# Two layers of cross attention on one core: the opening's order, idle products on the matrix engine, and the places of the second layer's weight loads

## The chip, the cores and the metric

The kernel runs on one core of a Trainium2 chip. A core has five engines that run their own instruction streams and meet only at semaphores: TensorE (PE, the matrix engine; PEld is its loading of stationary operands), VectorE (DVE), ScalarE (ACT), GpSimd (POOL) and SyncE (SP), which here issues every DMA. PE writes its results to PSUM, eight banks here; the other engines copy them to SBUF. The metric is device time in microseconds (us), from the kernel's own runs; a profiled execution gives the trace.

## The reference

Two layers of cross attention, each with its residual, over 32 batches of 256 tokens with 320 channels. Keys and values come from 77 context rows of 512 channels a batch; both layers read the same context. There are 20 heads of 16 channels. The reference also has object, other and image-prompt keys, but the context has 77 rows only, so those slices are empty and add nothing.

```python
def layer(x, ctx, Wq, Wk, Wv, Wo, bo):        # cut to what is computed
    q, k, v = heads(x @ Wq), heads(ctx @ Wk), heads(ctx @ Wv)
    p = softmax(einsum('bhsd,bhld->bhsl', q, k) / sqrt(16))
    return merge(einsum('bhsl,bhld->bhsd', p, v)) @ Wo + bo + x
x = layer(x, ctx, *layer0)                     # x: (32, 256, 320) float32
x = layer(x, ctx, *layer1)                     # ctx: (32, 77, 512) float32
```

## The kernel before

All products are made of single-pass products: each float32 operand is split into a rounded half and the rest (called the low half), and a product is rounded·rounded + rounded·low + low·rounded. So every X, C (context), weight, Q and K exists as a pair: XS[0:3]/XS[3:5], CHI/CLO, QH/QL, KH/KL. ACT mostly makes the rounded half, DVE or POOL subtract it to get the low half.

**Units.** 512 tokens (two batches) are a unit; there are 16 a layer, 32 in all (`NU`), and two units share a context window w of four batches. A unit's work: `Q(u, m)` for m = 0, 1, 2 projects the tokens (m = 2 is the last 64 channels, whose rounded and low columns are summed by `q_half_copy` and `q_sum`); `K(w, m)` and `V(w, t)` project the context; `run(u, k, n, ...)` for k = 0 to 4 (a group of four heads each) does two things at once, the scores of unit u for the softmax (into pA) and the scores of unit n = u + 1, tokens by keys (into pR), from which `maxima(n, k, ...)` on DVE takes each token's maximum; `max_rows(u)` transposes these maxima (ACT copies them to Mt), and the next unit's `run` subtracts them through a product with `neg`, a matrix of −1. `S(u, k)` on ACT is the exponential; `PV(u, k)` multiplies by the values with a column of ones for the sums; `sums`, `natural`, `put_recips` and `spread` on SP rearrange by DMA; `normalise` on POOL multiplies by the reciprocals of the sums; `split_o` splits O; `out(u, m)` is the output projection, two units later (z = u − 2), and DVE's `out` adds bias and residual; `store` writes. An even unit also projects K, V of the next window.

**Order.** Nothing schedules: each engine's list of calls is written out by hand, first the opening (the calls ahead of `for u in range(NU - 1)`), in which units 0 and 1 get their Q, K, V and unit 0 its maxima, then the loop. A call waits for semaphores and holds all that stands behind it on its engine. `take(key, bank, ...)` takes a bank of PSUM and waits for those who read its last content; `run` takes two banks at its start and two at step 10.

**Weights.** Each weight is loaded by SP (`weight_load`), rounded by ACT (`weight_hi`), and its low half made by POOL (`weight_lo`, for Wk of layer 0 DVE). The name's last digit is the layer: Wq0, Wq1. Layer 1's loads are issued in units 10 to 15 through one buffer, `stage`, each after the low half of the one before.

**Queues.** SP issues one DMA after the other and stands at its waits. `load_x(u)` is two DMAs; the second brings the last 64 channels twice, to partitions 0 to 63 and 64 to 127:

```python
sp.dma_start(X32[:, x, 2, :],
             src[256:C, cols].rearrange("(h p) n -> h p n", h=1).broadcast_to([2, 64, N])).then_inc(d_x[x], 16)
```

Places that the prediction speaks of: PE's `K(0, 2, 6)`, `Q(0, 0, 7)`, `max_rows(0, 3)` and `V(1, 0, 1)` in the opening; DVE's `split_first`, the line that converts `neg`, `q_sum(1)`; POOL's `weight_lo("Wq", 0)`, `split_x(1)`, `weight_lo("Wo", 0)`, `split_c(1)`; and SP's loads.

Of the kernel before, what the change touches and what calls it, by code (L numbers as in the profile page):

```python
# [46 lines left out]
def build(nc, a):  # L47
    with ExitStack() as ctx:
# [85 lines left out]
        d_const, d_neg, d_c = (sem(f"d_{n}") for n in ("const", "neg", "c"))  # L134
# [66 lines left out]
        def _(pe):  # L201
# [87 lines left out]
            def project(p, W, S, m, ready=None):  # L289
# [187 lines left out]
            K(0, 2, 6)  # L477
            Q(0, 0, 7)
# [16 lines left out]
            for u in range(NU - 1):  # L495
                n, z, w = u + 1, u - 2, u // 2 + 1
                if u % 2 == 0:
                    run(u, 0, n, 2, 0)
                    K(w, 0, 3)
                    K(w, 1, 1)  # L500
                    Q(u + 1, 1, 2)
                    out(z, 1, 0)
                    run(u, 1, n, 2, 0)
                    out(z, 0, 3)
                    if u < NU - 4:
                        V(w, 2, 0)
# [16 lines left out]
                    out(z, 2, 2)  # L523
# [54 lines left out]
        def _(act):  # L578
# [27 lines left out]
            def K(w, m):  # L606
# [8 lines left out]
                if w == 0:  # L615
                    act.wait_ge(d_const, 48)
# [132 lines left out]
            weight_hi("Wo", 0)  # L749
            Q(1, 0)  # L750
            q_half_copy(1)
            max_rows(0)
            for u in range(NU - 1):
                n, v, z, w = u + 1, u - 1, u - 2, u // 2 + 1
                if u % 2 == 0:
# [3 lines left out]
                    K(w, 1)  # L759
                    Q(u + 1, 1)  # L760
# [752 lines left out]
```

## Time and profile before

| | |
|---|---|
| median of 2 runs | 961.19 us (960.7 to 961.67) |
| profiled execution, its own time | 960.94 us |
| its span, first to last instruction | 959.1 us |
| mean granted clock of PE | 0.977 |
| PE busy | 905.4 us (94%), 12,730 products |
| DVE, ACT, POOL busy | 689.2 (72%), 539.8 (56%), 399.0 (42%) |
| DMA | 112.57 MB, mean 117 GB/s |
| chain that ended last, by engine | PE 39%, DMA 21%, SP's queue 18%, DVE 9% |
| exponentials, L710 | 160 of 1,876 ns on ACT |
| maxima, L950 | 480 reductions of 576 ns (mean) on DVE |

A line of the timeline is: start in us from the span's start, time from the first to the last of a merged group, engine, line of the kernel, operation, output<-inputs, shape, and in brackets the idle time of the engine ahead of it with what released it. A line without brackets did not wait. The clock is given as a share of 2.4 GHz; 0.5 is 1.2 GHz. PE's busy time is not a measure of how well it is used, since products are pipelined.

### The profile page before, as it was taken

The numbers are of one execution on the slowest core, as the hardware profiler recorded it, in microseconds if no ns is written. First come the engines' busy times: TensorE is split into PE (matmuls) and PEld (weight loads), VectorE is DVE, ScalarE is ACT, GpSimd is POOL, SyncE is SP. The second block draws the span as 40 slices with busy tenths as digits, with TensorE's granted clock in tenths as the row PEclk, the third lists the DMA queues.
The fourth block names the chain that finished last, engine by engine and source line by source line (L and its number), as shares of the span: only waits on it lengthen the run. The fifth ranks groups of instructions, "written<-read, shape, count | busy, mean of one in ns | idle before, by whom it ended". The sixth has DMA issues, their size and how long they took to land.

```text
span 959.1 us, 30509 instructions
## 1 busy us (share of the span) xinstructions
PE 905.4 (94%) x12730; PEld 696.4 (73%) x12730; DVE 689.2 (72%) x1223; ACT 539.8 (56%) x547; POOL 399.0 (42%) x227
## 2 busy tenths in 40 slices
PE   6787999999999999999899999999999999999797
PEld 4675777768777776777678777777878777777565
DVE  4755686776868677687677878686786868677456
ACT  3254556555656665565656656555665656656452
POOL 3413353344625434473533655344354625432313
PEclk8897999999999999999999999999999999999999
DMA  7203344534444454456445344454534544443332
GB/s 212 81 2 87 86 128 120 143 93 118 116 132 128 123 147 111 103 134 167 130 116 144 94 124 134 124 140 101 141 90 126 142 126 131 107 121 98 93 99 83
DMA packets 80535, 112.57 MB, mean 117 GB/s; under 512 B 21200, under 2 KB 37878, under 8 KB 80400
## 3 DMA queue, kind: packets, MB, share of 16 engines
q1 hardware_dynamic: 80400, 110.62, 43.2%
q8 instruction: 103, 1.69, 0.8%
q14 instruction: 32, 0.26, 0.1%
HBM read 60.24 MB, written 22.24 MB: 86 GB/s over the span
## 4 chain that ended last, share of the span: by engine, by line
PE 39%; DMA 21%; SPq 18%; DVE 9%; issue 7%; ACT 4%; POOL 2%; DVEq 0%; ACTq 0%; POOLq 0%
PE pR L301 14%; SPq L1333 7%; PE pR L422 6%; DMA X<-in_xT 6%; PE pA L369 5%; DMA y<-X 5%; PE pR L356 4%; DMA X<-y 4%; SPq L1340 3%; SPq L1303 3%; ACT P L710 3%; DVE Oraw L965 2%; DMA out<-X 2%; SPq L1367 2%; PE pA L375 2%
## 5 line engine op out<-in xcount | busy, mean ns | idle before, releaser
L710 ACT ACTIVATE P<-pA 77x2048 f32<-77x2048 f32 x160 | 300.2, 1876 | 186.8 <-PE pA L375 186.7
L950 DVE TENSOR_REDUCE Mx<-pR 128x4 f32<-128x308 f32 (+1 forms) x480 | 259.7, 576 | 37.0 <-PE pR L356 33.2
L1196 POOL TENSOR_TENSOR On<-On,OS 128x1024 f32<-128x1024 f32 (+1 forms) x58 | 105.6, 1842 | 286.4 <-DMA OS<-rd 286.4
L301 PE MATMUL pR<-OS,Wo 128*128 128x512 f32 x638 | 169.8, 405 | 6.3 <-DVE OS L1006 5.6
L301 PE MATMUL pR<-XS,Wq 128*128 128x512 f32 x638 | 167.7, 402 | 1.7 <-DVE Mx L950 1.6
L356 PE MATMUL pR<-KH,QH 32*128 32x154 f32 x1280 | 138.9, 296 | 23.8 <-ACT P L710 15.1
L422 PE MATMUL pR<-P,VA 77*17 77x256 f32 x2480 | 158.8, 388 | 0.8 <-ACT P L710 0.5
L356 PEld LDWEIGHTS pR<-KH,QH 32*128 32x128 f32 x1280 | 97.9, 188 | 83.3 <-issue 45.7
L369 PE MATMUL pA<-QH,KH 32*77 32x256 f32 x1280 | 148.7, 297 | 0.1
L301 PEld LDWEIGHTS pR<-OS,Wo 128*128 128x128 f32 x638 | 114.7, 189 | 35.2 <-issue 5.7
L369 PE MATMUL pA<-QL,KH 32*77 32x256 f32 x1280 | 138.4, 280 | 0.0
L369 PE MATMUL pA<-QH,KL 32*77 32x256 f32 x1280 | 138.2, 279 | 0.0
L1161 POOL TENSOR_TENSOR XS<-X,XS 128x1024 fp32r<-128x1024 f32 x31 | 73.9, 2383 | 152.6 <-ACT XS L604 152.6
L301 PEld LDWEIGHTS pR<-XS,Wq 128*128 128x128 f32 x638 | 115.8, 189 | 28.3 <-issue 2.6
L422 PEld LDWEIGHTS pR<-P,VA 77*17 77x17 f32 x2480 | 72.7, 113 | 66.6 <-issue 33.0
L375 PE MATMUL pA<-Mt,neg 32*77 32x128 f32 x2560 | 105.6, 227 | 0.0
L375 PEld LDWEIGHTS pA<-Mt,neg 32*77 32x77 f32 x2560 | 101.1, 144 | 0.0
L1015 DVE SCALAR_TENSOR_TENSOR X<-pR,bias,X 128x512 f32<-128x512 f32 (+1 forms) x93 | 68.9, 742 | 44.6 <-PE pR L301 44.1
L369 PEld LDWEIGHTS pA<-QL,KH 32*77 32x77 f32 x1280 | 93.4, 145 | 0.0
L369 PEld LDWEIGHTS pA<-QH,KL 32*77 32x77 f32 x1280 | 92.9, 144 | 0.0
L369 PEld LDWEIGHTS pA<-QH,KH 32*77 32x77 f32 x1280 | 85.6, 144 | 2.2 <-issue 1.6
L1203 POOL TENSOR_TENSOR OS<-On,OS 128x1024 fp32r<-128x1024 f32 x31 | 74.0, 2389 | 30.3 <-ACT OS L733 30.3
(150 smaller groups left out, 1194.7 us busy)
## 6 DMA issues: line engine op xcount, KB each, us to landing
On<-Oraw SPq DMA_DIRECT2D x248, 64.0 KB, 2.7
OS<-rd SPq DMA_DIRECT2D x58, 256.0 KB
C<-in_cT SPq DMA_DIRECT2D x16, 616.0 KB, 7.9
X<-in_xT SPq DMA_DIRECT2D x16, 512.0 KB
y<-X SPq DMA_DIRECT2D x16, 512.0 KB, 4.1
X<-y SPq DMA_DIRECT2D x16, 512.0 KB
out<-X SPq DMA_DIRECT2D x15, 512.0 KB, 4.1
X<-in_xT SPq DMA_DIRECT2D x16, 256.0 KB
```

The costliest lines, as they stand in the source:

```text
L301: f = pe.matmul(p[:, :], W[:, k, c0:c0 + 128], S[:, s, :], start=(i == 0), stop=(i == len(pairs) - 1))
L356: return pe.matmul(pR[:, (second if j > 1 else first) + j % 2, t * LK:t * LK + LK], QH[32 * j:32 * j + 32, n % 2, c0:c0 + 128], kt, start= ...
L369: pe.matmul(pA[0:L, j, h * SQ:h * SQ + SQ], kt[:, pp * L:pp * L + L], Q_[32 * j:32 * j + 32, u % 2, c0:c0 + SQ], start=(i == 0), stop=Fals ...
L375: return pe.matmul(pA[0:L, j, t * 128:t * 128 + 128], neg[32 * j:32 * j + 32, i:i + 1].broadcast_to([32, L]), Mt[32 * j:32 * j + 32, :], s ...
L422: f = pe.matmul(bank[32 * j:32 * j + D + 1, b * SQ:b * SQ + SQ], VA[0:L, u % 2, b, h:C + H:H], src, start=True, stop=True, skip_group_chec ...
L710: act.activation(P[0:L, i % PR, :, :], pA[0:L, :, :], ACT.Exp, scale=float(D) ** -0.5).then_inc(p_done, 1)
L950: dve.tensor_reduce(Mx[:, :].rearrange("p (j i) -> p j i", j=4)[:, j:j + banks, i:i + 4], pR[:, bank:bank + banks, 0:2 * LK].rearrange("p ...
L1015: dve.scalar_tensor_tensor(out=X32[0:M, x, m, :], in0=p[0:M, :], scalar=bias[0:M, l, m:m + 1], in1=X32[0:M, x, m, :], op0=ALU.add, op1=ALU ...
L1161: pool.tensor_tensor(XS[:, 3:5, :], X32[:, x, 0:2, :], XS[:, 0:2, :].bitcast(F32), ALU.subtract).then_inc(x_lo, 1)
L1196: pool.tensor_tensor(On[rows, blocks, :], On[rows, blocks, :], recips(u, part).bitcast(F32), ALU.mult).then_inc(o_mul, 1)
L1203: pool.tensor_tensor(OS[:, 3:5, :], On[:, 0:2, :], OS[:, 0:2, :].bitcast(F32), ALU.subtract).then_inc(o_lo, 1)
L1333: sp.dma_start(On[32 * j + D * r:32 * j + D * r + D, 0:2, :], Oraw[32 * j:32 * j + D, r:r + 3:2, :]).then_inc(d_on[r], 16)
```

## The change

It changes the order of the opening on all engines, adds products whose results nothing reads, and moves the loads and splits of weights.

- **SP.** The mask is loaded second. After X(0) and Wq, SP waits until X(0) has landed, then issues Wv, X(1), C(1), ident, neg, bias and Wo. Mask, ident and bias get a semaphore each. Wk1 is issued at the end of unit 9 instead of in unit 10, Wq1 at the end of unit 13 instead of early in unit 14, and Wv1 behind the reciprocals' two DMAs of unit 13.
- **PE.** `spend(bank, products)` issues that many products of 128x512 from Wk into a bank. Eleven stand ahead of the first Q; four in unit 0; and `out` of a unit that doesn't exist spends 8, 8 and 5 in unit 1. Q(0, 0) takes its five products with Wq's rounded half first and waits for the low half ahead of the sixth. V(0, 0) and V(0, 1) stand together, Q(1, 0) ahead of the fifth `run`. In unit 0 the order is Q(1, 1), K(1, 0), V(1, 2), run, four spent products, K(1, 1).
- **ACT.** K(0, 0) ahead of the split of X(0); Wo's rounded half behind the maxima's copy; in unit 0 another order; Wq1's rounded half in unit 14 behind the second exponential.
- **DVE.** The low halves of K(0, 0) ahead of X(0)'s, unit 0's maxima ahead of most of Q's and K's low halves, and `neg` behind q_sum(1).
- **POOL.** C(1) is split ahead of Wo's low half; Wo1's low half stands behind both normalisations of unit 17; the zeroing of `stage` moves from unit 17 to unit 19.

The core of the diff:

```diff
             def project(p, W, S, m, ready=None, rounded_first=False):
...
+                    if rounded_first:
+                        pairs.sort(key=lambda e: e[1])
...
+                    if rounded_first and i == 5:
+                        weights("Wq", 0)
...
+            def spend(bank, products):
+
+                p = take(("spent",), bank)
+                for i in range(products):
+                    pe.matmul(p[:, :], Wk[:, 0, 256:384], Wk[:, 1, 0:N], start=True, stop=True)
+
             def out(u, m, bank):
                 if u < 0:
+                    spend(bank, 8 if m < 2 else 5)
                     return
...
+                    if u == 0:
+
+                        Q(1, 1, 2)
+                        K(w, 0, 3)
                         V(w, 2, 0)
+                        run(u, 1, n, 2, 0)
+                        spend(3, 4)
+                        K(w, 1, 1)
...
             load_c(0)
+            sp.dma_start(mask[:, :], a["mask"]).then_inc(d_mask, 16)
             weight_load("Wk", 0)
             load_x(0)
             weight_load("Wq", 0)
...
+            sp.wait_ge(d_x[0], 32)
             weight_load("Wv", 0)
             load_x(1)
+            load_c(1)
+            sp.dma_start(ident[:, :], a["ident"]).then_inc(d_ident, 16)
+            sp.dma_start(neg_raw[:, :], a["neg"]).then_inc(d_neg, 16)
+            sp.dma_start(bias[:, :, :].rearrange("p a b -> p (a b)"), a["bias"]).then_inc(d_bias, 16)
             weight_load("Wo", 0)
-            load_c(1)
...
-                    if u == NCH - 6:
-                        weight_load("Wk", 1)
...
+                    put_recips(v, 0)
+                    put_recips(v, 1)
                     if u == NCH - 3:
                         weight_load("Wv", 1)
-                    put_recips(v, 0)
-                    put_recips(v, 1)
...
+                    if u == NCH - 7:
+                        weight_load("Wk", 1)
+                    if u == NCH - 3:
+                        weight_load("Wq", 1)
```

On PE the opening from the last part of K(0, 2) (L245) to its last runs (L356, in the changed kernel L364) stands so before; L301 (L305) are Q's products, L285, L274 and L277 V's:

```order
L245 MATMUL pA<-CS,Wk 64x308 x4
L301 MATMUL pA<-XS,Wq 128x512 x16
L356 MATMUL pR<-KH,QH 128x154 x8
L301 MATMUL pA<-XS,Wq 128x512 x5
L356 MATMUL pR<-KH,QH 128x154 x8
L285 MATMUL pA<-Wv,CS 128x320 x12
L356 MATMUL pR<-KH,QH 128x154 x8
L285 MATMUL pA<-Wv,CS 128x320 x12
L356 MATMUL pR<-KH,QH 128x154 x8
L274 MATMUL pA<-Wv,CS 116x320 x4
L277 MATMUL pA<-Wv,CS 52x320 x4
```

And now:

```order
L245 MATMUL pA<-CS,Wk 64x308 x4
L466 MATMUL pR<-Wk 128x512 x11
L305 MATMUL pA<-XS,Wq 128x512 x16
L364 MATMUL pR<-KH,QH 128x154 x8
L305 MATMUL pA<-XS,Wq 128x512 x5
L364 MATMUL pR<-KH,QH 128x154 x8
L285 MATMUL pA<-Wv,CS 128x320 x24
L364 MATMUL pR<-KH,QH 128x154 x8
L274 MATMUL pA<-Wv,CS 116x320 x4
L277 MATMUL pA<-Wv,CS 52x320 x4
L364 MATMUL pR<-KH,QH 128x154 x8
L305 MATMUL pA<-XS,Wq 128x512 x8
```

Eleven products that nothing reads stand ahead of the first Q, two parts of V stand together, and Q(1, 0) stands ahead of the last run of the opening.

On DVE, the place ahead of the first groups of maxima before (L837 is X(0)'s last low half, L1027 the conversion of neg, L874 K's low halves, L885 and L886 `k_sum`, L950 the maxima):

```order
L837 TENSOR_TENSOR XS<-X,XS 64x512
L1027 CAST neg<-neg_raw 128x20
L874 SCALAR_TENSOR_TENSOR KL<-pA,mask,KH 128x4x77 x4
L885 TENSOR_TENSOR Kt<-pA,Kt 64x2x77
L886 TENSOR_TENSOR Kt<-pA,Kt 64x2x77
```

And the place behind the last maxima (L991) now, where neg (L1088) stands behind the sums of Q(1, 2) (L960, L961); L952 are Q's low halves:

```order
L991 TENSOR_REDUCE Mx<-pR 128x2x4
L952 TENSOR_TENSOR QL<-pA,QH 128x512 x2
L952 TENSOR_TENSOR QL<-Qt,QH 128x256
L960 TENSOR_TENSOR Qt<-pA,Qt 64x256
L961 TENSOR_TENSOR Qt<-pA,Qt 64x256
L1088 CAST neg<-neg_raw 128x20
L944 CAST QH<-Qt 128x256
```

The conversion of neg moved from ahead of K's low halves to behind the last maxima of unit 0 and four more instructions.

On POOL, the low half of X(1) (L1161, L1164), of Wo (L1181, L1182) and the split of C(1) (L1151 to L1154) stand so before:

```order
L1161 TENSOR_TENSOR XS<-X,XS 128x1024
L1164 TENSOR_TENSOR XS<-X,XS 64x512
L1181 TENSOR_TENSOR Wo<-stage,Wo 128x3x64
L1182 TENSOR_TENSOR Wo<-stage,Wo 128x3x256
L1151 CAST CS<-C 128x4x308
L1153 TENSOR_TENSOR CS<-C,CS 128x4x52
L1154 TENSOR_TENSOR CS<-C,CS 128x4x308
```

And now:

```order
L1215 TENSOR_TENSOR XS<-X,XS 128x1024
L1218 TENSOR_TENSOR XS<-X,XS 64x512
L1205 CAST CS<-C 128x4x308
L1207 TENSOR_TENSOR CS<-C,CS 128x4x52
L1208 TENSOR_TENSOR CS<-C,CS 128x4x308
L1235 TENSOR_TENSOR Wo<-stage,Wo 128x3x64
L1236 TENSOR_TENSOR Wo<-stage,Wo 128x3x256
```

C(1) is split directly behind X(1), and Wo's low half comes last.

## Rows read from the trace of the kernel before

**Rows 1.** The page, part 2: clock granted to PE in 40 slices.

```profile
PEclk8897999999999999999999999999999999999999
```

**Rows 2.** Timeline of PE, opening: start us, duration us, instruction, [idle before, releaser].

```profile
19.68 5.85 PE L301 MATMUL pA<-XS,Wq 128*128 128x512 f32 x16 [6.36 <-POOL Wq L1182]
...
43.26 3.57 PE L285 MATMUL pR<-Wv,CS 128*128 128x320 f32 x12 [4.56 <-POOL CS L1154]
...
46.76 0.49 PE L356 MATMUL pR<-KH,QH 32*128 32x154 f32 x2
...
52.07 2.00 PE L301 MATMUL pR<-XS,Wq 128*128 128x512 f32 x8
...
55.53 0.34 PE L356 MATMUL pR<-KH,QH 32*128 32x154 f32 x2 [1.46 <-issue]
```

**Rows 3.** Timeline of ACT, opening: splits of X(0) and X(1).

```profile
14.14 1.48 ACT L604 ACTIVATE XS<-X 128x1536 fp32r<-128x1536 f32 x1 [6.12 <-DMA X<-in_xT]
...
27.81 1.47 ACT L604 ACTIVATE XS<-X 128x1536 fp32r<-128x1536 f32 x1
```

**Rows 4.** Timeline of DVE, opening.

```profile
16.91 0.96 DVE L837 TENSOR_TENSOR XS<-X,XS 64x512 fp32r<-64x512 f32 x1
...
17.91 1.67 DVE L1027 CAST neg<-neg_raw 128x20 fp32r<-128x20 f32 x1
...
26.02 1.57 DVE L950 TENSOR_REDUCE Mx<-pR 128x4 f32<-128x308 f32 x3 [2.87 <-PE pR L356]
...
34.75 0.42 DVE L911 TENSOR_TENSOR QL<-Qt,QH 128x256 fp32r<-128x256 f32 x1
...
40.60 2.88 DVE L911 TENSOR_TENSOR QL<-Qt,QH 128x256 fp32r<-128x256 f32 x1
```

**Rows 5.** Timeline of POOL, opening.

```profile
17.29 2.25 POOL L1182 TENSOR_TENSOR Wq<-P,Wq 128x768 fp32r<-128x768 f32 x1
...
29.36 2.40 POOL L1161 TENSOR_TENSOR XS<-X,XS 128x1024 fp32r<-128x1024 f32 x1 [6.51 <-ACT XS L604]
...
31.83 1.28 POOL L1164 TENSOR_TENSOR XS<-X,XS 64x512 fp32r<-64x512 f32 x1
...
38.51 1.21 POOL L1151 CAST CS<-C 128x1232 fp32r<-128x1232 f32 x1
...
40.38 2.82 POOL L1154 TENSOR_TENSOR CS<-C,CS 128x1232 fp32r<-128x1232 f32 x1
```

**Rows 6.** Busy time in stretches; last columns clock, DMA share, GB/s.

```profile
25.00:26.00 1.00, 1.00 (x12) 0.56 (x11) 0.00 (x0) 0.43 (x1) 0.00 (x0) 1.00 0.14 48
...
82.00:99.00 17.00, 14.09 (x189) 9.57 (x189) 6.63 (x13) 7.78 (x6) 4.64 (x3) 0.50 0.38 89
```

**Rows 7.** Timeline of SP's issues, opening: load of Wv.

```profile
8.07 1.72 SPq L1255 DMA_DIRECT2D P<-in_Wv  x1
```

**Rows 8.** Timeline of ACT: first exponentials of units 1 to 4.

```profile
79.72 1.87 ACT L710 ACTIVATE P<-pA 77x2048 f32<-77x2048 f32 x1 [3.59 <-PE pA L375]
...
108.11 1.88 ACT L710 ACTIVATE P<-pA 77x2048 f32<-77x2048 f32 x1 [1.64 <-PE pA L375]
...
140.19 1.88 ACT L710 ACTIVATE P<-pA 77x2048 f32<-77x2048 f32 x1 [3.75 <-PE pA L375]
...
163.04 1.88 ACT L710 ACTIVATE P<-pA 77x2048 f32<-77x2048 f32 x1 [0.29 <-PE pA L375]
```

**Rows 9.** Timelines in the middle: DVE and PE, POOL, PE.

```profile
368.31 0.55 DVE L977 RECIPROCAL small<-small 32x64 f32<-32x64 f32 x1 [3.03 <-DMA small<-Oraw]
...
369.79 0.34 PE L356 MATMUL pR<-KH,QH 32*128 32x154 f32 x2 [2.08 <-DVE X L1015]
...
460.66 0.41 PE L356 MATMUL pR<-KH,QH 32*128 32x154 f32 x2 [3.24 <-ACT P L710]
...
461.66 1.81 POOL L1182 TENSOR_TENSOR Wq<-stage,Wq 128x768 fp32r<-128x768 f32 x1
...
567.06 2.09 PE L301 MATMUL pR<-OS,Wo 128*128 128x512 f32 x8 [1.76 <-DVE OS L1006]
```

More of the change, by code:

```diff
@@ L132, in build @@
         w_lo = {n: sem(f"s_w_lo_{n}") for n in ("Wk", "Wv", "Wq", "Wo")}
-        d_const, d_neg, d_c = (sem(f"d_{n}") for n in ("const", "neg", "c"))
+        d_mask, d_ident, d_bias, d_neg, d_c = (sem(f"d_{n}") for n in ("mask", "ident", "bias", "neg", "c"))
         d_va = [sem(f"d_va{i}") for i in range(2)]
@@ L306, in Q @@
                     return
+                first = u == 0 and m == 0
+                if first:
+                    pe.wait_ge(w_hi, WORDER.index("Wq0") + 1)
+                elif u % NCH == 0:
+                    weights("Wq", u // NCH)
                 pe.wait_ge(x_lo, 2 * u + 2)
-                if u % NCH == 0:
-                    weights("Wq", u // NCH)
                 mark("Q", u, m)
                 p = take(("Q", u, m), bank, (q_lo[m], u + 1) if m < 2 else (q_summed, u + 1))
-                project(p, Wq, XS, m).then_inc(q_pe, 1)
+                project(p, Wq, XS, m, rounded_first=first).then_inc(q_pe, 1)
             def max_rows(u, bank):
@@ L522, in _ @@
                     run(u, 2, n, 2, 0)
-                    out(z, 2, 2)
+                    if u:
+                        out(z, 2, 2)
                     Q(u + 2, 2, 3)
@@ L1025, in _ @@
             split_first()
+            K_lo(0, 0)
+            split_first_x()
+            K_lo(0, 1)
+            k_sum(0)
+            maxima(0, 0, 0, 1, 2)
+            K_hi(0, 2)
+            q_sum(0)
+            maxima(0, 1, 0, 1, 2)
+            Q_hi(0, 2)
+            maxima(0, 2, 0, 1, 2)
+            V(0, 2)
+            Q_lo(0, 1)
+            maxima(0, 3, 0, 1, 2)
+            maxima(0, 4, 0, 1, 2)
+            Q_lo(0, 0)
+            Q_lo(1, 0)
+            Q_lo(0, 2)
+            q_sum(1)
             dve.wait_ge(d_neg, 16)
             dve.tensor_copy(neg[:, :], neg_raw[:, :]).then_inc(neg_done, 1)
[L1028 to L1045 removed]
             Q_hi(1, 2)
@@ L1052, in _ @@
                     maxima(n, 0, 1, 0, 2)
-                    K_hi(w, 0)
-                    split_o(z)
-                    K_lo(w, 0)
-                    K_lo(w, 1)
-                    Q_lo(u + 1, 1)
-                    if u == NU - 2:
+                    if u == 0:
+                        Q_lo(1, 1)
+                        K_hi(w, 0)
+                        K_lo(w, 0)
+                        V(w, 2)
+                        maxima(n, 1, 1, 0, 2)
+                        K_lo(0, 2)
+                        K_lo(w, 1)
+                    elif u < NU - 2:
+                        K_hi(w, 0)
+                        split_o(z)
+                        K_lo(w, 0)
+                        K_lo(w, 1)
+                        Q_lo(u + 1, 1)
+                        out(z, 1)
+                        maxima(n, 1, 1, 0, 2)
+                        recip_last(v)
+                        recip(v)
+                        out(z, 0)
+                        if u < NU - 4:
+                            V(w, 2)
+                    else:
+                        split_o(z)
+                        Q_lo(u + 1, 1)
                         recip_last(v)
@@ L1384, in _ @@
             weight_load("Wq", 0)
-            for dst, src in ((ident[:, :], a["ident"]), (mask[:, :], a["mask"]),
-                             (bias[:, :, :].rearrange("p a b -> p (a b)"), a["bias"])):
-                sp.dma_start(dst, src).then_inc(d_const, 16)
-            sp.dma_start(neg_raw[:, :], a["neg"]).then_inc(d_neg, 16)
+            sp.wait_ge(d_x[0], 32)
             weight_load("Wv", 0)
             load_x(1)
+            load_c(1)
+            sp.dma_start(ident[:, :], a["ident"]).then_inc(d_ident, 16)
+            sp.dma_start(neg_raw[:, :], a["neg"]).then_inc(d_neg, 16)
+            sp.dma_start(bias[:, :, :].rearrange("p a b -> p (a b)"), a["bias"]).then_inc(d_bias, 16)
             weight_load("Wo", 0)
-            load_c(1)
             values(0)
```

104 lines of the change are left out of this document (48 added, 56 removed).

## The prediction, made before the changed kernel was timed

> **What bounds the kernel now.** I read the page's forty slices first: PE is busy nine tenths or more almost everywhere, and its granted clock is below full in the first four slices only [rows 1]. So what can be won lies in the first 96 us and in single waits behind them. Next the timelines of the opening: PE stands 6.36 us ahead of its first Q and 4.56 us ahead of V(1,0) [rows 2], released by POOL both times. Then the windows: from 82 to 99 us, which is unit 1, the clock is 0.50, its lower level of 1.2 GHz [rows 6]. Last the starts of the exponentials, which cut the span into units [rows 8]: unit 1 takes 108.11 − 79.72 = 28.39 us, unit 3, the same program with an output projection in it, 163.04 − 140.19 = 22.85 us. In the middle three waits stand near the loads of the second layer's weights [rows 9].
>
> The sum is made against the profiled execution, 960.94 us (span 959.1), which is 0.25 us under the median of the runs, 961.19.
>
> **The opening.** All times are from the span's start.
>
> *X(0).* ACT begins its split at 14.14, when X(0) lands [rows 3]. The mask's load now stands ahead of Wk: one more issue on SP, between 0 (the queue is full anyway) and 1.72, the issue shown [rows 7]. I take 0.4, nearer to nothing, since that row stands in a full queue. Everything below is later by it.
>
> *The first Q.* PE waited for POOL's low half of Wq, 17.29 + 2.25 = 19.54 [rows 5], and did Q(0,0) and Q(0,1) from 19.68 to 25.53, mostly at the lower clock [rows 2]. Now five products need only X(0)'s halves, which DVE had finished at 16.91 + 0.96 = 17.87 [rows 4]: start 18.4. The other three wait for the low half, 20.1. The eleven idle products cost 11 × 0.25 = 2.75 us, a quarter us being an eighth of 2.00 [rows 2]; they run from 13.7 (19.68 − 6.36 + 0.4) to 16.5, in time that was idle. PE then stands 1.9 us instead of 6.36, and I take the full clock to hold. Three and eight products, 11 × 0.25: Q(0,1) ends at 22.8, 2.7 us earlier.
>
> *The last maxima.* DVE reduces five groups of unit 0, 1.57 us each [rows 4]: 7.85. The first can start at 23.2. In the new order seven short instructions stand between the first and the fifth group, at about 0.42 [rows 4] 2.9 us; Q's other low halves stand behind. Without a wait the fifth would end at 34.0. The runs on PE now have V(0,0), V(0,1), V(0,2) and Q(1,0) between them, so I allow 1.8 us of waits: 35.8.
>
> *The sister's chain.* SP now waits for X(0) before it issues Wv, X(1) and C(1). X(1)'s last block (262 KB) goes by few engines: 48 GB/s at 0.14 of 16 [rows 6], 5.4 us. Ahead of it on the same engines lie shares of Wv and of X(1)'s first block, 74 KB each at 24 GB/s: 3.1 us. With 3 us for issues, first bytes and landing X(1) is there at 14.6 + 3.1 + 5.4 + 3.0 = 26.1. The bounds are 23.1 (no such 3 us) and 34.3: before, X(1) had landed by 27.81, as ACT's split there waits for nothing [rows 3], and Wv's issue moves from 8.07 [rows 7] to 14.6, so if all follows that, 6.5 us later. I take 26.1, since the row is that very transfer. Then 1.48 for ACT's split, 3.75 for POOL's (29.36 to 33.11), and directly behind it the split of C(1), 38.51 to 43.20, 4.7 us [rows 5]: 36.1. Before, Wo's low half stood between. V(1,0) starts at 36.2 instead of 43.26, and takes 2.0 us at full clock (12 products of 320 columns, by the 0.25 for 512, 1.9), not 3.57 [rows 2]: PE could begin run(0,0) at 38.3.
>
> *neg.* run(0,0) also waits for DVE's conversion of neg, which moves from 17.91 to behind q_sum(1), about 2.6 us after the last maxima: 38.4. There ACT has just finished Wo's rounded half, and POOL splits Wo. In the trace this conversion, 20 columns wide, took 1.67 us and ended at 19.58, with POOL's instruction (19.54); the 256-column Q low half took 2.88 beside POOL's C split (to 43.20) and 0.42 elsewhere [rows 4, 5]. So I let neg wait for POOL's second Wo instruction: 40.1, and run(0,0) starts at 40.2 instead of 46.76. **6.6 us.** The Trainium skill (SBUF — State Buffer, Who interferes with whom) says that a DVE copy in a two-port mode and a GpSimd instruction hold a shared port pair exclusively, and the later one blocks until the other ends; the trace agrees, 1.67 us for 20 columns. By that rule run(0,0) starts at 40.2, without it at 38.5, and the sum below would be 1.6 us lower.
>
> *Unit 0.* From run(0,0) to the first exponential of unit 1 it took 79.72 − 46.76 = 32.96 us [rows 2, 8]. Its 1.46 us wait [rows 2] becomes about 0.9: K(1,0)'s halves on DVE, 2 us, behind 1.2 us of V(1,2) on PE. Four idle products add 4 × 0.25 = 1.0, a new wait for ACT's rounded K(1,1) 1.0. PE's wait for maxima ahead of V(1,2) and the lower clock after it go. I take −0.5; −3 if only the gains come, +2.5 if only the new costs.
>
> **Unit 1.** 8 + 8 + 5 idle products stand where later odd units have outputs of the same count. They cost 21 × 0.25 = 5.2 us of PE, which lies in waits for the exponential. Nothing of an output's inputs is waited for. With unit 3's length the unit takes 22.85 instead of 28.39: **5.5 us.** If the clock stays low instead, see the rivals.
>
> **The middle.** Wk1's load leaves unit 10 for the end of unit 9. There the reciprocals waited 3.03 us for a small transfer, and PE 2.08 for what stood behind it [rows 9]: **−2.1**; X(12) is issued some 5 us after the new place, so I charge it nothing (at most 1.7, as 655 KB at two engines' 24 GB/s each has 41 KB on each). Wq1's load moves ahead of X(16), its ACT split behind S(14,1): PE's wait of 3.24 [rows 9] shortens by about such a split, 1.48 for X [rows 3], and I count 1.1 for the lower clock behind so long a wait. But POOL's low half of Wq1, finished at 461.66 + 1.81 [rows 9], stays where it is, and Q(16,2) now has to wait for it, about 1.4 us: **−1.2**. Wo1's low half goes behind both normalisations: PE's 1.76 for the tail of unit 16's output [rows 9] loses 1.0, as POOL's split of O still blocks DVE's tail: **−1.0**. Wv1's load goes behind two small DMAs: **+0.2**. The zeroing of the stage in unit 19 instead of 17 and the separate semaphores for mask, ident and bias cost nothing: their loads lie some 8 us ahead of their readers.
>
> **Sum.** 6.6 + 0.5 + 5.5 + 2.1 + 1.2 + 1.0 − 0.2 = 16.7. New hand-overs between engines, some eight at 0.1 us, give back 0.8. 960.94 − 15.9 = **945.0 us**, 1.7% under the median.
>
> **The rivals.**
>
> *More of it comes.* neg slips between POOL's instructions (1.6), the hand-overs cost nothing (0.8), and unit 14's wait goes whole (1.4 more): 941.2. For it: neg misses POOL's second instruction by a tenth of a us in my walk. Against: DVE's next copies then meet POOL. Chance 0.23.
>
> *The clock falls all the same.* PE stands 1.9 us ahead of the first Q, and in unit 0 two thin runs with waits on both sides follow each other, like the stretch of unit 0 in which it fell before (the 9 in the third slice [rows 1]). The first Q's then take about 2 us more, unit 0 about 3: 950. Chance 0.16.
>
> *Sisters late.* X(1) at the upper bound, 34.3, moves run(0,0) by up to 8.2: 953. Against: the engines that carry it were the last to finish before too. Chance 0.07.
>
> *The products hold no clock.* Unit 1 then keeps its 28.39, and 21 products at half the clock, 10.5 us, fill about 5 us of its waits and add the rest: 945.0 + 5.5 + 5.5 = 956. The change would then not do what it says. Chance 0.04.
>
> *Slower.* One mechanism: the lower clock through units 0 and 1 together. PE's dense work there, about 24 us a unit, would take 1.7 times that: 12 us more in unit 0 and 11 in unit 1: 968. It decides from the point where the lower clock costs more than the 15.9 won, some 32 us at half the speed. Against: the outputs of unit 3 hold the full clock in the same places, with equal counts. Chance 0.02.
>
> **How the numbers follow.** My forecast has 0.48. Its own spread, from unit 0's bounds and the middle, is 942 to 949. The range reaches down to 939 for the first rival with unit 0's better bound, and up to 952 for the clock and late sisters; what is left out is under 2 in 10. Two per cent, about what a measurement here tells from no change, lies at 942.0: faster 0.24, within 0.74, slower 0.02.
>
> **What would show it.** Right: PE's first Q near 18.4 with the clock at full through 24 us; V(1,0) near 36; run(0,0) near 40, released by DVE's neg, its conversion over 1 us long; S(1,0) to S(2,0) under 23.3; no 2 us wait in unit 11. Wrong: the clock below full between 52 and 60 or in unit 1; ACT waiting for X(1) beyond 27 us; a new wait of S(10,1) on X(12). A time over 952 would mean that the clock or the held transfers went otherwise; one under 939, that unit 0 has less in it than I count.

## The result, and the profile after

The changed kernel takes 943.93 us (median of 11 executions, 938.08 to 946.97). The kernel before, timed next to it, takes 965.71 (10 executions, 960.70 to 970.14): ratio 0.9769, 95% interval 0.9737 to 0.9801. Two later repeats gave 946.69 against 964.89 (0.9783, 0.9744 to 0.9823; one disturbed execution of 961.48 us is left out) and 947.00 against 963.14 (0.9811, 0.9761 to 0.9860). So the gain is 16 to 22 us, about 2%. The time predicted, 945.0, lies among the three medians. The gain predicted, 15.9, is a little short, since the two executions of the kernel before that were known, 960.70 and 961.67, are low ones among those seen since.

The profiled pair shows less: 946.97 after against 960.94 before, spans 945.2 and 959.1. The page of the changed kernel, its clock in 40 slices (beside [rows 1]) and the shares of the chain that ended last:

```profile
span 945.2 us, 30582 instructions
...
PEclk9999999999999999999999997999999999999998
...
PE 46%; DMA 19%; SPq 16%; DVE 9%; issue 5%; ACT 3%; POOL 1%; DVEq 0%; ACTq 0%; POOLq 0%
```

The clock is at nine tenths or more in the first 24 slices; a dip stands at slice 25 (567 to 591 us). PE's share of the chain rose from 39 to 46%, while those of DMA (21 to 19%) and SP's queue (18 to 16%) fell. Opening, timeline of PE (beside [rows 2]; L466 is the products that nothing reads):

```profile
13.51 2.69 PE L466 MATMUL pR<-Wk 128*128 128x512 f32 x11
17.43 1.38 PE L305 MATMUL pA<-XS,Wq 128*128 128x512 f32 x5 [1.23 <-DVE XS L878]
19.04 1.20 PE L305 MATMUL pA<-XS,Wq 128*128 128x512 f32 x4 [0.23 <-POOL Wq L1236]
...
35.59 2.00 PE L285 MATMUL pR<-Wv,CS 128*128 128x320 f32 x12
38.69 0.34 PE L364 MATMUL pR<-KH,QH 32*128 32x154 f32 x2 [1.10 <-DVE neg L1088]
```

The first Q starts at 17.43 instead of 19.68, V(1,0) at 35.59 instead of 43.26 and in 2.00 us instead of 3.57, run(0,0) at 38.69 instead of 46.76. ACT, DVE and POOL behind it, by their timelines (beside [rows 3 to 5]):

```profile
13.54 1.49 ACT L634 ACTIVATE XS<-X 128x1536 fp32r<-128x1536 f32 x1 [1.73 <-DMA X<-in_xT]
...
24.96 1.49 ACT L634 ACTIVATE XS<-X 128x1536 fp32r<-128x1536 f32 x1 [0.76 <-DMA X<-in_xT]
...
36.79 0.60 ACT L688 ACTIVATE Qt<-pA 64x512 f32<-64x512 f32 x1 [2.98 <-DVE QL L952]
37.41 0.28 ACT L728 ACTIVATE Mt<-pR 128x128 fp32r<-128x128 f32 x1
...
37.84 0.83 ACT L625 ACTIVATE Wo<-stage 128x768 fp32r<-128x768 f32 x1
...
36.28 0.41 DVE L952 TENSOR_TENSOR QL<-Qt,QH 128x256 fp32r<-128x256 f32 x1
...
37.85 0.42 DVE L961 TENSOR_TENSOR Qt<-pA,Qt 64x256 f32<-64x256 f32 x1
38.19 0.16 DVE L1088 CAST neg<-neg_raw 128x20 fp32r<-128x20 f32 x1
...
32.23 2.82 POOL L1208 TENSOR_TENSOR CS<-C,CS 128x1232 fp32r<-128x1232 f32 x1
38.75 0.77 POOL L1235 TENSOR_TENSOR Wo<-stage,Wo 128x192 fp32r<-128x192 f32 x1 [3.70 <-ACT Wo L625]
```

X(0) and X(1) had landed by 13.54 and 24.96, where ACT's splits begin. The conversion of neg took 0.16 us, not 1.67 as in [rows 4]: POOL's split of Wo came after it. ACT's rounded half of Wo, which POOL waits for, stands behind ACT's copy of the third block of unit 1's Q, and that copy waited 2.98 us until DVE had read unit 0's from the same buffer, Qt, for its low half (L952). Exponentials of units 1 to 3 (beside [rows 8]) and the windows of unit 1 (columns as in [rows 6]; PEclk, DMA share and GB/s come last):

```profile
70.93 1.88 ACT L740 ACTIVATE P<-pA 77x2048 f32<-77x2048 f32 x1 [3.59 <-PE pA L383]
...
93.37 1.88 ACT L740 ACTIVATE P<-pA 77x2048 f32<-77x2048 f32 x1 [1.50 <-PE pA L383]
...
125.45 1.88 ACT L740 ACTIVATE P<-pA 77x2048 f32<-77x2048 f32 x1 [3.75 <-PE pA L383]
```

```profile
75.00:80.00 5.00, 4.99 (x94) 3.22 (x97) 2.81 (x5) 3.22 (x3) 2.95 (x2) 1.00 0.47 85
...
85.00:90.00 5.00, 5.00 (x86) 3.37 (x78) 3.54 (x8) 2.82 (x3) 1.62 (x1) 1.00 0.30 107
```

Unit 1 takes 93.37 − 70.93 = 22.44 us instead of 28.39, at the full 2.4 GHz. By then 14.7 us are won; behind it the profiled pair loses 0.8 on balance. The middle (beside [rows 9]):

```profile
448.10 1.43 PE L305 MATMUL pR<-XS,Wq 128*128 128x512 f32 x5 [1.56 <-POOL Wq L1236]
...
576.13 3.62 PE L430 MATMUL pR<-P,VA 77*17 77x256 f32 x32 [3.48 <-DVE QL L952]
...
567.83 1.90 DVE L944 CAST QH<-Qt 128x256 fp32r<-128x256 f32 x1 [0.17 <-PE pA L383]
...
570.36 4.31 DVE L952 TENSOR_TENSOR QL<-Qt,QH 128x256 fp32r<-128x256 f32 x1
...
567.17 3.72 POOL L1250 TENSOR_TENSOR On<-On,OS 128x1024 f32<-128x1024 f32 x2 [10.52 <-DMA OS<-rd]
570.84 2.39 POOL L1257 TENSOR_TENSOR OS<-On,OS 128x1024 fp32r<-128x1024 f32 x1
573.16 1.22 POOL L1205 CAST CS<-C 128x1232 fp32r<-128x1232 f32 x1
```

In unit 18 PE stood 3.48 us for a DVE instruction that took 4.31 us instead of 0.41 beside three POOL instructions without a gap. Behind that wait PE's clock fell to its lower level (window of PE alone; the last columns are the clock, DMA share and GB/s), and the unit took 38.82 us instead of 34.16:

```profile
580.00:585.00 5.00, 5.00 (x55) 0.50 0.39 59
```

All profiles, cut at the starts of the first exponentials S(u, 0) of units 0, 1, 2, 9, 20 and 31 (us):

| profile | S(0,0) | unit 0 | unit 1 | S(2,0) | units 9 to 19 | units 20 to 30 |
|---|---|---|---|---|---|---|
| before | 48.67 | 31.05 | 28.39 | 108.11 | 308.42 | 303.81 |
| changed | 40.14 | 30.79 | 22.44 | 93.37 | 313.24 | 300.82 |
| changed, second | 39.76 | 30.80 | 22.44 | 93.00 | 308.33 | 306.62 |
| changed, third | 39.65 | 30.82 | 22.46 | 92.93 | 308.36 | 311.27 |
| no products | 40.78 | 33.50 | 27.43 | 101.71 | 310.38 | 306.08 |
| opening's products only | 39.66 | 33.82 | 31.45 | 104.93 | 303.66 | 306.47 |
| before, with unit 1's products | 49.48 | 31.00 | 22.43 | 102.91 | 311.41 | 304.74 |
| without the four | 40.00 | 30.81 | 22.43 | 93.24 | 309.82 | 305.31 |
| without the four, second | 40.08 | 30.82 | 22.44 | 93.34 | 300.44 | 303.78 |
| loads of layer 2 as before | 39.92 | 30.82 | 22.44 | 93.18 | 317.01 | 306.70 |
| neg ahead | 40.10 | 30.81 | 22.47 | 93.38 | 305.80 | 304.68 |
| Mt and neg ahead | 40.38 | 30.95 | 22.46 | 93.79 | 305.09 | 306.41 |
| Wo in the way | 41.03 | 30.82 | 22.44 | 94.29 | 305.25 | 303.89 |
| Wo1 behind the split | 39.84 | 30.83 | 22.45 | 93.12 | 304.60 | 303.28 |

In the changed order, with unit 1's products in it, the first two units repeat: unit 0 takes 30.79 to 30.95 us, unit 1 22.43 to 22.47. Units 9 to 19 do not: in the nine profiles that have them in the changed kernel's order the same instructions take 300 to 313 us. The profiled pair happens to set the highest of the changed order against the lowest of the old one.

### The profile page after: what moved, and what is told of

It is laid out like the page before. It is cut to its first block, busy times and chain, and to the rows that moved or that the text cites. A ratio compares the mean times of both kernels' runs of the same rounds, so it can differ in the third digit from the quotient of the medians.

```text
span 945.2 us, 30582 instructions
## 1 busy us (share of the span) xinstructions
PE 908.0 (96%) x12766; PEld 696.9 (74%) x12766; DVE 688.8 (73%) x1223; ACT 540.0 (57%) x547; POOL 399.4 (42%) x227
## 4 chain that ended last, share of the span: by engine, by line
PE 46%; DMA 19%; SPq 16%; DVE 9%; issue 5%; ACT 3%; POOL 1%; DVEq 0%; ACTq 0%; POOLq 0%
PE pR L305 18%; PE pR L430 8%; DMA X<-in_xT 6%; SPq L1387 6%; PE pA L377 5%; PE pR L364 5%; DMA y<-X 4%; DMA X<-y 4%; SPq L1394 3%; PE pA L383 2%; ACT P L740 2%; DVE Oraw L1006 2%; SPq L1357 2%; DMA out<-X 2%; SPq L1421 2%
## 5 line engine op out<-in xcount | busy, mean ns | idle before, releaser
L991 DVE TENSOR_REDUCE Mx<-pR 128x4 f32<-128x308 f32 (+1 forms) x480 | 259.5, 576 | 34.2 <-PE pR L364 30.4
L305 PE MATMUL pR<-OS,Wo 128*128 128x512 f32 x638 | 170.6, 407 | 2.9 <-DVE OS L1047 2.2
L305 PE MATMUL pR<-XS,Wq 128*128 128x512 f32 x638 | 166.7, 400 | 2.7 <-POOL Wq L1236 1.6
L364 PE MATMUL pR<-KH,QH 32*128 32x154 f32 x1280 | 137.4, 293 | 17.5 <-ACT P L740 8.7
L364 PEld LDWEIGHTS pR<-KH,QH 32*128 32x128 f32 x1280 | 96.7, 186 | 77.2 <-issue 44.0
L377 PE MATMUL pA<-QH,KH 32*77 32x256 f32 x1280 | 146.3, 293 | 0.1
L305 PEld LDWEIGHTS pR<-OS,Wo 128*128 128x128 f32 x638 | 115.3, 190 | 31.7 <-issue 3.3
L305 PEld LDWEIGHTS pR<-XS,Wq 128*128 128x128 f32 x638 | 115.2, 188 | 29.2 <-POOL Wq L1236 2.0
L377 PE MATMUL pA<-QH,KL 32*77 32x256 f32 x1280 | 136.2, 276 | 0.0
L377 PE MATMUL pA<-QL,KH 32*77 32x256 f32 x1280 | 136.2, 276 | 0.0
```

Source lines behind the costliest of these rows:

```text
L364: return pe.matmul(pR[:, (second if j > 1 else first) + j % 2, t * LK:t * LK + LK], QH[32 * j:32 * j + 32, n % 2, c0:c0 + 128], kt, start= ...
L377: pe.matmul(pA[0:L, j, h * SQ:h * SQ + SQ], kt[:, pp * L:pp * L + L], Q_[32 * j:32 * j + 32, u % 2, c0:c0 + SQ], start=(i == 0), stop=Fals ...
L991: dve.tensor_reduce(Mx[:, :].rearrange("p (j i) -> p j i", j=4)[:, j:j + banks, i:i + 4], pR[:, bank:bank + banks, 0:2 * LK].rearrange("p ...
```

## The experiments

**The changed kernel again**, no edit, twice.

> The changed kernel once more, unaltered, as the measure for its neighbours on the same chip. It also tells whether unit 18's new wait belongs to the change: there PE waited 3.48 us ahead of a PV while DVE's low half of Q's third block took 4.31 us instead of 0.41, beside 7.2 us of POOL instructions without a gap. Theory 1: POOL's low half of Wo1, put ahead of the split of O, lets the transfers that read On start about a us late in every execution, so the unit takes 37 to 39 us again. Rival: it is a coincidence of a tenth of a us between two queues, and this execution shows a unit 18 of 32 to 34 us, with a time nearer to 940 than to 947.

> The changed kernel a third time, unaltered, as the measure for its two neighbours. So far its executions lie between 938 and 948 us, with the same first three units (93.0 to 93.4 us to the first exponential of unit 2). Theory: what scatters is the middle, where the same instructions took 809 to 818 us from there to unit 31 in six profiles; this one stands at 93.0 to 93.5 us at unit 2 and in that band behind it.

Measured: 946.69 us (941.06 to 947.58) and 947.00 us (938.87 to 951.10). S(2,0) came at 93.00 and 92.93 us. For the third profile the 92.93, and the 818.8 us from there to unit 31, lie just outside what was expected (93.0 to 93.5; 809 to 818). Unit 18 took 33.02 and 35.26 us. In the second profile POOL stood 2.39 us between normalising and splitting O, and DVE's low half, in that pause, took 0.41. In the third it fell beside POOL's normalisation and took 2.10:

```profile
572.49 0.41 DVE L952 TENSOR_TENSOR QL<-Qt,QH 128x256 fp32r<-128x256 f32 x1
...
574.10 2.38 POOL L1257 TENSOR_TENSOR OS<-On,OS 128x1024 fp32r<-128x1024 f32 x1 [2.39 <-ACT OS L763]
```

```profile
566.76 2.10 DVE L952 TENSOR_TENSOR QL<-Qt,QH 128x256 fp32r<-128x256 f32 x1
...
566.17 3.85 POOL L1250 TENSOR_TENSOR On<-On,OS 128x1024 f32<-128x1024 f32 x2 [11.05 <-DMA OS<-rd]
```

The first fence is the second profile, the other the third. So the rival holds for the unit: the 38.8 us are no fixed cost, but a meeting of two queues; in the third PE waited 2.54 us for DVE's copy of O instead. The rival's time, nearer to 940 than to 947, did not come.

**No products; the opening's eleven alone.**

```diff
-            spend(3, 11)          # first kernel only
-                        spend(3, 4)
-                    spend(bank, 8 if m < 2 else 5)
```

> The changed kernel without any of the products that nothing reads (11 in the opening, 4 in unit 0, 21 in unit 1). Theory 1, they hold the clock: PE then stands some 4 us ahead of its first Q, its clock falls to the lower level there, Q's first products take 2 us longer, unit 1 takes 27 to 28.5 us instead of 22.4, unit 0 up to 3 us more: 7 to 11 us slower than the changed kernel. Rival, the whole gain is the order of the loads: the time stays within 1 us of the changed kernel, unit 1 stays at 22 to 23 us.

> The changed kernel with the opening's eleven products, without the 4 of unit 0 and the 21 of unit 1. Theory 1: the opening up to the first run of units 0 and 1 is that of the changed kernel (38.7 us), unit 1 takes 27 to 28.5 us at a granted clock near 0.5 to 0.6 in its middle, and the time is 5 to 8 us above the changed kernel's. Rival, once the clock is full through the opening it stays full: unit 1 at 22 to 23.5 us, time within 1 us of the changed kernel's.

Measured: 958.95 us (0.9932 of before, 0.9909 to 0.9954) and 953.94 us (0.9884, 0.9857 to 0.9911), 12.3 and 7.3 above the changed kernel. The first, PE's timeline and two windows:

```profile
17.40 2.90 PE L305 MATMUL pA<-XS,Wq 128*128 128x512 f32 x6 [3.98 <-DVE XS L875]
...
41.01 3.61 PE L305 MATMUL pR<-XS,Wq 128*128 128x512 f32 x8 [0.25 <-DVE Mx L988]
```

```profile
50.00:55.00 5.00, 4.01 (x33) 3.73 (x36) 3.28 (x3) 2.78 (x3) 3.07 (x2) 0.66 0.00 0
...
85.00:90.00 5.00, 4.00 (x58) 3.13 (x51) 1.66 (x3) 2.47 (x2) 0.00 (x0) 0.50 0.32 105
```

Theory 1 holds: PE stands 3.98 us, its granted clock from 17 to 20 us is 0.55 (1.00 in the changed kernel), and it falls again in unit 0 and in unit 1. To S(2,0) that costs 1.0 + 2.7 + 5.0 = 8.7 us beside the second profile; the other 3.6 lie behind, within the middle's scatter. What is left without any product, the new order and the moved loads, is worth 6 us (958.95 against 964.89; 6.4 at S(2,0) in the profiles).

With the eleven alone the clock is 1.00 from 17 to 20 us and run(0,0) starts at 38.20, as expected. Then it falls in unit 0 (33.82 us), is full again from 60 to 74 us, and falls once more as unit 1 begins, at 73.48. There it is 0.50 from 76 to 98 us, without any product only from 80 to 92: so unit 1 took 31.45 us, beyond the 27 to 28.5 expected. What keeps it low for longer is open. At S(2,0) this profile is 3.2 us behind that without products, though its runs are 5.0 faster; units 2 to 19 made that up, so the 5.0 can't be put down to the eleven.

**Unit 1's products in the kernel before**, nothing else.

```diff
                 if u < 0:
+                    if u == -1:
+                        spend(bank, 8 if m < 2 else 5)
                     return
```

> The kernel before with one thing added: the 8, 8 and 5 products that nothing reads in unit 1, nothing else moved. Theory 1: unit 1 falls from 28.4 us to 22.4 to 23.5 us by them alone, and the time is 5 to 6 us under the kernel before. Rival A, the products hold the clock only when it enters unit 1 at full, which the new opening brings: here they run at the lower clock, 10.5 us of PE, and unit 1 stays at 28 to 31 us, the time within 2 us of the kernel before or above it. Rival B: the unit falls, and later units give it back.

Measured: 957.79 us against 964.48 (0.9935, 0.9900 to 0.9971). Its exponentials:

```profile
80.48 1.88 ACT L717 ACTIVATE P<-pA 77x2048 f32<-77x2048 f32 x1 [3.59 <-PE pA L375]
...
102.91 1.87 ACT L717 ACTIVATE P<-pA 77x2048 f32<-77x2048 f32 x1
```

Unit 1 takes 22.43 us by these 21 products alone, 5.96 less than before, and the runs fell by 6.7. The granted clock is 1.00 in every window of 2 us from 64 to 112 us; before, it was 0.50 from 82 to 98. Theory 1 is shown. Rival A's slow unit did not come, but its condition was not met either: in the old opening the clock falls more than once, yet it was full again ahead of unit 1, with these products as before without them (1.00 from 66 to 80 us). Whether the products would lift a clock that is low when the unit begins is not shown.

**Without unit 0's four**, twice.

```diff
-                        spend(3, 4)
```

> The changed kernel without the four products of unit 0 alone; the 11 and the 21 stay. In the run with the 11 alone PE's clock fell in unit 0, in the third and fourth slices of the page, and unit 1 began at the lower clock. Theory 1: the four products are what keeps unit 0 at full clock: without them unit 0 takes 33 to 34 us instead of 30.8, and unit 1, begun at the lower clock with 21 products in it, 23 to 28 us: 3 to 7 us slower than the changed kernel. Rival: they only cost their 1.0 us, and unit 0 takes 29.8 to 30.8 us, the time the same.

> The changed kernel without unit 0's four products, again. In one profile the clock stayed full through unit 0 without them (30.8 us), in the run without the 21 as well it fell there at 48 us (33.8 us), though PE's program up to the end of unit 0 is the same in both. Theory 1: without the four the clock falls in unit 0 in some executions, each costing 3 us or more; the times then lie 1 to 3 us above the changed kernel's in the mean and some reach 949. Rival: the four do nothing, and the times are the changed kernel's within 1 us.

Measured: 946.32 and 942.48 us. Unit 0 took 30.81 and 30.82 us, as with them, and S(2,0) came at 93.24 and 93.34. In these profiles the rival holds: the four neither cost nor bring anything. The second time is 4.5 us under the changed kernel's 947.00 next to it, more than the rival's 1 us; its profile is quicker only behind the opening (300.44 and 303.78 us for units 9 to 19 and 20 to 30, against 308.36 and 311.27). That unit 1 began at the lower clock with the eleven alone, as the first expectation says, is not so (see above). But PE's program to the end of unit 0 is the same as in the run with the eleven alone, where the clock fell. PE, its clock, DMA share and GB/s there, and then without the four:

```profile
46.00:48.00 2.00, 1.29 (x48) 1.00 0.00 0
48.00:50.00 2.00, 1.69 (x7) 0.52 0.00 0
```

```profile
46.00:48.00 2.00, 1.43 (x48) 1.00 0.00 0
48.00:50.00 2.00, 1.36 (x10) 1.00 0.00 0
```

In both PE stood twice for 1.0 us, ahead of run(0,1) and of K(1,1). One execution lost the clock there, two did not. What decides is left open.

**The second layer's loads where the kernel before has them**: SP's loads, ACT's rounding of Wq1, POOL's low half of Wo1 and the zeroing of `stage`.

```diff
-                    if u == NCH - 7:
-                        weight_load("Wk", 1)
+                    if u == NCH - 6:             # in the even units, behind load_x(u + 3)
+                        weight_load("Wk", 1)
 ...
                     normalise(u - 1, 0)
-                    normalise(u - 1, 1)
                     if u == NCH + 1:
                         weight_lo("Wo", 1)
+                    normalise(u - 1, 1)
```

> The changed kernel with the second layer's weight loads (Wk1, Wv1, Wq1 with its rounding, Wo1's low half and the zeroing behind it) where the kernel before has them. Theory 1, the prediction's terms: units 11, 14 and 18 take 2.1, 1.2 and 1.0 us more and unit 13 0.2 less, 4 us slower in all. Rival, what the moves win they give back in the units beside them (units 9, 10, 13 and 18 took 1.9, 0.9, 1.2 and 4.7 us more in the changed kernel's profile): the time is within 1 us of the changed kernel's or up to 4 us below it, with unit 11 near 25 and units 9 and 10 near 22.7 and 32.9.

Measured: 949.98 us (945.34 to 954.35), 3.3 above the changed kernel next to it and 0.9836 of before (0.9795 to 0.9876). The three waits of [rows 9] are back, on PE:

```profile
356.01 0.34 PE L364 MATMUL pR<-KH,QH 32*128 32x154 f32 x2 [2.87 <-DVE X L1058]
...
449.53 0.49 PE L364 MATMUL pR<-KH,QH 32*128 32x154 f32 x2 [4.59 <-ACT P L740]
...
557.45 3.10 PE L305 MATMUL pR<-OS,Wo 128*128 128x512 f32 x7 [2.02 <-DVE OS L1047]
```

This profile took 317.01 us for units 9 to 19. The three profiles of the old order, this one among them, average 312.3, nine of the changed one 307.3. The one unit whose ranges stand apart is unit 11: 23.01 to 23.82 us in the nine, 25.06 to 27.46 in the three. Units 9 and 10 give back little of it in the means (0.6 more and 0.2 less), so the rival fell. That Wk1's move wins its term is shown. Theory 1's 4 us in all fit the 3.3 measured, but the executions of the two kernels overlap, and for units 13, 14 and 18 alone the scatter is as large as the terms.

**What run(0,0) waits for**: neg's conversion moved up; then ACT's copy of the maxima as well.

```diff
 maxima(0, 4, 0, 1, 2)
+dve.wait_ge(d_neg, 16)
+dve.tensor_copy(neg[:, :], neg_raw[:, :]).then_inc(neg_done, 1)
 ...
 q_sum(1)
-dve.wait_ge(d_neg, 16)
-dve.tensor_copy(neg[:, :], neg_raw[:, :]).then_inc(neg_done, 1)
 ...
+max_rows(0)                # ACT, second kernel only; it also has Wo1 behind the split
 q_half_copy(1)
-max_rows(0)
```

> The changed kernel with DVE's conversion of neg moved up, from behind the sum of Q's third block to directly behind the last maxima of unit 0, where PE is at V(1,0). Theory 1, run(0,0) waits for neg alone: PE's wait of 1.02 to 1.10 us ahead of run(0,0) goes, run(0,0) starts when V(1,0) ends, near 37.3 to 37.6 us, and the kernel ends up to 1 us earlier, less than rounds of this kernel tell. The conversion itself, begun at 34.7 to 35.2 while POOL still splits C(1), takes up to 0.6 us instead of 0.16. Rival: run(0,0) goes early, but S(0,0) and run(0,1) wait for what they waited for before (K's low halves), and the first exponential of unit 1 starts at 70.6 to 70.9 as it did.

> The changed kernel with three moves: DVE's conversion of neg directly behind the last maxima; ACT's copy of the transposed maxima ahead of its copy of Q's third block, which stands for DVE's low half of Q; POOL's low half of Wo1 behind the split of unit 16's O. With neg alone moved, PE waited for ACT's copy of the maxima instead (1.18 us), so run(0,0) did not start earlier. Theory 1: now neither is late, run(0,0) starts as V(1,0) ends, near 37.4 us, the first exponential of unit 1 near 69.7 instead of 70.7, unit 18 takes 32.0 to 32.5 us: 1.5 us less than the changed kernel in all, less than its runs scatter. Rival: run(0,0) starts at 37.4, but K(1,0)'s low half sets run(0,1) as before (45.96 to 46.34), and unit 1 starts where it did.

Measured: 945.11 and 944.96 us, no gain that stands out of the scatter. PE, in the first and in the second kernel, and DVE in the second:

```profile
38.64 0.34 PE L364 MATMUL pR<-KH,QH 32*128 32x154 f32 x2 [1.18 <-ACT Mt L728]
```

```profile
38.80 0.34 PE L364 MATMUL pR<-KH,QH 32*128 32x154 f32 x2 [1.18 <-issue]
...
35.12 0.17 DVE L1084 CAST neg<-neg_raw 128x20 fp32r<-128x20 f32 x1
...
37.96 0.42 DVE L961 TENSOR_TENSOR Qt<-pA,Qt 64x256 f32<-64x256 f32 x1
```

run(0,0) does not start earlier either time, so in both the theory and the rival's early start fell. The releaser named changes while the wait stays. In the changed kernel neg, the copy of the maxima and the sum of Q's third block ended at 38.35, 37.69 and 38.27, all behind ACT's copy at 36.79. By the code run(0,0) also waits until four banks of PSUM are free, and one of them, which Q(1,2) wrote, is free when that sum (L961) has read it, at 38.38 in the second kernel. In all twelve profiles with the changed opening run(0,0) starts 0.41 or 0.42 us behind the end of this sum, with neg and the copy ahead of it as well as without. So the rows point to the bank as the wait that holds; a kernel with the sum earlier was not tried.

**Wo in the way.** ACT's rounded half of Wo ahead of Q(1,0)'s, so that POOL's split runs where the prediction had put it.

```diff
+            weight_hi("Wo", 0)
             Q(1, 0)
             q_half_copy(1)
             max_rows(0)
-            weight_hi("Wo", 0)
```

> The changed kernel with ACT's rounded half of Wo ahead of Q(1,0)'s, so that POOL begins its low half of Wo directly behind C(1), near 35 us, and runs it to 37.8 us; nothing else moves. Theory 1, the prediction's rule that a DVE instruction of this kind stands until POOL's ends: DVE's low half of Q's third block, which began at 35.9 and took 0.41 us, takes 1.5 to 2.3 us now; ACT's copy behind it, the sum of Q's third block, neg and run(0,0) start as much later, run(0,0) at 39.5 to 40.5 us as predicted. Rival: each runs at its own pace, DVE's instruction takes 0.4 us and run(0,0) starts at 38.3 to 38.7 us.

Measured, one execution: 941.08 us. DVE, POOL and PE:

```profile
36.16 1.43 DVE L952 TENSOR_TENSOR QL<-Qt,QH 128x256 fp32r<-128x256 f32 x1
...
35.45 1.86 POOL L1236 TENSOR_TENSOR Wo<-stage,Wo 128x768 fp32r<-128x768 f32 x1
...
39.57 0.34 PE L364 MATMUL pR<-KH,QH 32*128 32x154 f32 x2 [2.11 <-DVE neg L1088]
```

DVE's low half took 1.43 us instead of 0.41 (just under the range expected) and ended 0.3 us behind POOL's instruction, at 37.59; run(0,0) started at 39.57. Theory 1 holds: a DVE instruction of this kind stands until POOL's ends, and run(0,0) is late by it. The conversion of neg itself came behind POOL here, at 39.08, and took 0.16 us; for it only the 1.67 us of [rows 4] speak.

**Wo1's low half behind the split of unit 16's O.**

```diff
-                    if u == NCH + 1:             # behind both normalisations
-                        weight_lo("Wo", 1)
 ...
                     split_o(u - 2)
+                    if u == NCH + 2:
+                        weight_lo("Wo", 1)
```

> The changed kernel with POOL's low half of Wo1 behind the split of unit 16's O in unit 18, no longer ahead of it. Theory 1: DVE's tail of that O and the transfers that read On start 2.4 us earlier, PE no longer stands for the tail of O ahead of unit 16's output (1.2 us in the second profile of the changed kernel), and unit 18 takes 31.5 to 32.5 us instead of 33.0 (38.8 in the first profile). Rival: PE then waits for the low half itself ahead of that output, up to 1.5 us, and unit 18 stays at 33 us or more.

Measured: 942.37 us (940.83 to 947.01). Unit 18 took 32.41 us, and 32.39 in the kernel above that has this edit too. PE then waited for the low half itself, the rival's wait:

```profile
549.80 2.14 PE L305 MATMUL pR<-OS,Wo 128*128 128x512 f32 x8 [0.84 <-POOL Wo L1236]
```

So theory 1 holds for the unit's length in two profiles, the rival for the wait. No version here beats the changed kernel by more than its executions scatter.

## Why the prediction was right or wrong, step by step

| term | predicted | profiled pair | other profiles |
|---|---|---|---|
| opening to run(0,0) | −6.6 | −8.07 | 38.19 and 38.30 for 38.69 |
| unit 0 from run(0,0) | −0.5 | −0.72 | |
| unit 1 | −5.5 | −5.95 | 22.43 to 22.47 us; −5.96 by the products alone |
| unit 11, Wk1 | −2.1 | −2.05 | means −3.2 |
| unit 14, Wq1 | −1.2 | −2.95 | means −2.0, ranges overlap |
| unit 18, Wo1 | −1.0 | +4.66 | means −0.8, ranges overlap |
| unit 13, Wv1 | +0.2 | +1.23 | means +0.5, ranges overlap |
| new hand-overs | +0.8 | not found | |

**Right.** The products hold the clock, and unit 1 then has unit 3's length. V(1,0) came at 35.59 for 36.2, the last maxima ended at 35.17 for 35.8, X(1) was not late, and unit 0's waits are of the size given (1.02 for 0.9; 0.84 for 1.0, the second put down to DVE's low half of K(1,1), which stands behind ACT's rounded one). The clock stayed full to 110 us. PE's wait for POOL's low half of Wq1 in unit 14 was 1.56 for 1.4. In the changed kernel the rivals "the clock falls all the same", "sisters late" and "the products hold no clock" fell; with the eleven alone the first did happen, in unit 0. The sign "a new wait of S(10,1) on X(12)" can't be read: PE's wait for that exponential was there before (0.84 us) and is 1.83 after, but the other profiles of the old order have 1.15 and 2.16.

**The step that failed: neg.** The prediction let DVE's conversion of neg wait for POOL's split of Wo, with run(0,0) at 40.2, and said that without this rule it would be 38.5; it was 38.69. DVE and POOL do hold each other up, as Wo in the way shows, but POOL was not there. The prediction has ACT done with Wo's rounded half when neg comes, at 38.4. In the profile neg ran from 38.19 to 38.35, ACT was done at 38.67 and POOL began at 38.75. Both queues hang on ACT's copy of the third block of unit 1's Q, which the prediction does not name: it stood 2.98 us for DVE's low half of unit 0's, which reads the same buffer. From the copy's end, at 37.39, neg came 0.80 us later and POOL 1.36. Neg took 0.16 us in every profile that has it there. Naming neg as the wait that matters was wrong too, as the two kernels with neg ahead show: the rows point to the bank that the sum of Q's third block frees. The rival "more of it comes" has neg's 1.6, though as a slip between two POOL instructions, and unit 14's whole wait, which also went in the profiled pair.

**Mis-sized terms.** X(0) had landed by 13.54, not 14.55, and X(1) by 24.96, not 26.1: I charged the mask's load 0.4 and counted the hold of Wv, X(1) and C(1) as a delay alone. X(0) is 0.6 earlier than before. That the hold does that was not tried. The hand-overs' 0.8 had no row behind it. Unit 11 was worth 3.2 in the means. The rival "slower" makes 12 and 11 us of 24 us that take 1.7 times as long, which alone would be 17 a unit; it does not say what takes up the rest.

**The size of the gain.** The base was two executions, 960.70 and 961.67; the four sets since have medians of 963.1 to 965.7. From such a base the sum gives 947 to 950, and the changed kernel's sets are 943.9 to 947.0: they won 0.2 to 5.9 us more than the sum's 15.9. The 1.5 for neg and the 0.8 for the hand-overs, which no row shows, would lie in that. So it is in part luck that 945.0 was met so closely: a base that was low and a gain that was small made up for each other. "Within 2%" came out on its edge, as the intervals of all three sets reach both sides of 0.98. I treated one profiled execution and two times as the kernel's time, while the middle alone scatters by over 10 us.

## What to carry to other kernels

Products whose results nothing reads can be worth far more than they cost where PE is thinly used: 21 of them, by the prediction's estimate 5.2 us of PE, put into waits it had anyway, took 6 us off one unit. Before a wait on one semaphore is shortened, list the other waits of the same call and follow each back: three ended within 0.7 us here, and moving one, then two, moved nothing. An engine's place in time depends on the whole queue ahead of it, so walk each queue down to its waits, and take the scatter of the base from more than one execution.

## What the runs showed of the hardware that was not expected

- A DVE instruction with both inputs in SBUF can stand through several POOL instructions. The low half at 570.36 stood 4.31 us, not only to the end of the POOL instruction that ran when it began (570.89) but past the next two, to 574.67; they followed each other without a gap, and the last of them ended at 574.38. In the third profile the low half ended at 568.86, beside POOL instructions that also follow without a gap. The Trainium skill (SBUF — State Buffer, Who interferes with whom) says that a DVE instruction with two SBUF inputs contends with a GpSimd instruction that reads SBUF, and it calls the shared port pair an exclusive lock. The 1.43 us beside POOL's split of Wo agree, while the row of 4.31 us shows that the end of one POOL instruction does not always let DVE in.
- The granted clock can fall in one execution and not in others of the same program: 0.52 in the window from 48 us with the eleven products alone, 1.00 twice with the same products to that point.
- The middle of this kernel, some 310 us of the same instructions, differs by up to 13 us between executions, while the first 93 us of the changed kernel's three profiles agree within 0.5. Which meetings of DMA and queues make up the 13 us was not followed.
